# A decoder layer in one kernel: a table asked for early, weight loads moved, two accumulator banks changed, and every place in the hand-written order redrawn

## Chip, cores and metric

One Trainium2 chip, one core. The metric is device microseconds of one execution of the whole kernel; lower is better. The runs of the kernel before gave 617.83 us (median of 3, from 616.39 to 619.74).

## What is computed

Input `x` is 32 sequences of 128 tokens with 128 channels, `ctx_1024` is 32 contexts of 77 tokens. Three sublayers follow each other, each closed by a residual sum and a layer norm:

```python
x = _layernorm(x + attn(x))         # linear attention
x = _layernorm(x + xattn(x, ctx))   # softmax cross attention, 16 heads of 8
x = _layernorm(x + ffn(x))          # 16 experts 128 -> 256 -> 128, 4 chosen per token
# attn: q = gelu(x Wq + bq) + 0.21; k = gelu(x Wk + bk) + 0.21; v = x Wv + bv
#   z = 1 / (q . mean(k));  kv = rope(k)^T v per head;  out = rope(q) kv * z; then a norm of out + x
# ffn: hmid = gelu(x w1[e] + b1[e]);  sum over e of weight[e] * (hmid w2[e] + b2[e])
```

All 16 experts are computed for all tokens; the router's weights are zero for those not chosen.

## The kernel before

The 32 sequences go through in 8 groups of 4 (512 tokens). Most products are made of two half-precision parts (a high part, and a low part for the remainder), three products each; some are full fp32.

**Bodies.** The program of every engine is a row of bodies, each with 64 places (16 experts of 4). A body does three things at once, for three different groups: the expert layer of group f, the cross attention of group f+1 and the linear attention of group f+2, with the entry into cross attention (products of the context, the q of cross attention) behind it. The first body has only the linear attention of group 0, the second the cross attention of group 0 and the linear attention of group 1; the expert layer of group 0 starts with the third. Body 1 to body 5 are alike; body 6 has no linear attention, body 7 only experts.

**Order by hand.** Dictionaries (L86 to L136) give the place of each step on each engine: `PE_AT`, `ACT_AT`, `DVE_AT`, `POOL_AT` for bodies 1 to 7, `..._ZERO` and `..._ONE` for the third body and the linear attention of group 1, `..._FIRST` and `..._EARLY` for the first two. Each engine goes through the places in order; inside a place the order is that of the code. A place is no time: an engine whose next step waits for a semaphore stands there with all that is behind it. So the numbers fix nothing but the order on each engine. `PE_FILL0` and `PE_FILL1` name products on zeros that TensorE (PE) makes ahead of a step of the first two bodies (`fill`, L759).

**Steps of linear attention** (`linear`, per engine): `x_t` transposes of x, `xl` its low part, `q` products and gelu, `kv01` and `kv23` the k and v products of the first and second pair of sequences, `kv23` on ScalarE (ACT) the gelu of k, `k_rot` and `q_sin` the rotary products on VectorE (DVE), `k_rot` (kr, L502) and `q_rot` (qr, L507) their sums on GpSimd (POOL), `k_mean`, `kv`, `den`, `out`, `res`, then two norms (`norm1`, `norm2`, `x1`), whose power of -1/2 is on POOL (L488). TensorE's results of this sublayer all go into one bank, `bE`; so `kv01` waits for the gelu of q (L795), which reads `bE`, and `kv23` for the v of the first pair (L797).

**Steps of entry and cross attention**: `cx_t`, `v1`, `k`, `x1_t`, `q_x` (L840 to L864); then `scores` (16 heads, L924) and their maxima on DVE (L1245), `max_t` (L874), `scores_t` (L939), exp on ACT (L679, which needs another table than gelu), `values` (L962), `u_t` (L890), `pairs` on DVE (normalize, L1278 and L1281), `ao_t`, `wo` (L902), the norm and `x2_t` (L908). q and k of the scores go through DRAM to be spread over the rows (queue of SP, L361 to L393); `scores` waits for the last of these loads.

**Steps of the experts**: `first` (w1, L1001 to L1003) into `bH`, gelu (L716), `second` of expert e three experts later (w2, L1022 to L1026) into `bY`; the sum over experts is `combine` on DVE (L1372), and the next `second` waits for it. Experts 0, 4, 8, 12 are fp32 (L1026); the others have a high part (a cast, `high`, on DVE for experts 2, 6, 10, 14 at L1361, on ACT for the rest, L705) and a low part `low` on POOL (L540), which `second` waits for. The router's `logits` and `weights` stand at the start of a body.

**Weights** (`high_weights`, `low_weights`): ACT issues the loads of w1 (L594, 2 MB) and of w2 in four pieces (L611, `LOAD_W`), makes high parts and scaled copies (`HIGH_W`, L600 and L602), POOL the low parts (`LOW_W`, L531). The exps of group 0 wait for four low parts, its first gelu of the experts for all seven.

Of the kernel before, what the change touches and what calls it, by code (L numbers as in the profile page):

```python
# [26 lines left out]
P = 128  # L27
B = 4
# [29 lines left out]
def constants():  # L58
# [19 lines left out]
    for k, v in cols.items():  # L78
# [7 lines left out]
PE_AT = dict(x_t=3, q=7, kv01=8, kv23=22, k_mean=28, kv=32, den=35, out=36, cx_t=43, v1=46, x1_t=54, k=54,  # L86
             q_x=63, scores=(8, 8, 10, 12, 13, 14, 20, 20), max_t=26, scores_t=(29, 35, 39, 40), values=(39, 40,
             42, 42), wo=55, x2_t=62, logits=0, c_t=57, b2=62, first=3, next=0, second=0, u_t=(43, 45), ao_t=49)
ACT_AT = dict(x_t=3, q=5, kv23=25, cx_t=42, x1_t=54, k=55, q_x=63, max_t=27, scores_t=(32, 38, 39, 40), x2_t=62,
              weights=0, c_t=61, gelu=1, high=3, u=(40, 45), ao_t=52)  # L90
DVE_AT = dict(high=3, q=23, kv01=17, kv23=22, k_rot=26, k_mean=26, kv=31, den=33, out=33, norm1=37, norm2=41,
              x1=49, v1=47, k=57, q_x=63, scores=(5, 8, 9, 11, 15, 16, 20, 20), max=22, pairs=(42, 47), wo=55,
              x2=59, x2_t=61, logits=0, weights=3, cw=11, b2=61, combine=0, finish=51, q_sin=31, sums=31, xl=1,
              cw_hl=42)
POOL_AT = dict(x_beta=31, k_rot=22, q_rot=23, res=34, norm1=39, norm2=41, x1=21, x2=57, finish=27, low=2)

PE_FIRST = dict(x_t=0, q=14, kv01=21, cx_t=26, kv23=40, v1=46, k=52, k_mean=51, kv=52, den=56, out=58, x1_t=58,
                q_x=63)
PE_EARLY = dict(scores=(0, 0, 4, 5, 5, 5, 5, 5), max_t=7, scores_t=(9, 14, 21, 30), values=(17, 30, 32, 36),
                u_t=(39, 47), ao_t=51, wo=54, x2_t=63)  # L100
PE_ONE = dict(x_t=0, q=0, kv01=0, kv23=1, k_mean=6, kv=12, den=18, out=23, cx_t=35, v1=51, k=53, x1_t=63,
              q_x=63)
PE_ZERO = dict(x_t=0, q=1, kv01=6, kv23=9, k_mean=26, kv=29, den=30, out=31, cx_t=39, v1=44, x1_t=51, k=56,
               q_x=63, scores=(4, 5, 6, 8, 13, 13, 19, 20), max_t=23, scores_t=(27, 29, 34, 36), values=(33, 35,
               38, 39), wo=50, x2_t=63, logits=0, c_t=48, b2=52, first=2, next=0, second=2, u_t=(40, 45),
               ao_t=47)
ACT_FIRST = dict(x_t=0, q=15, cx_t=24, kv23=22, k=32, x1_t=63, q_x=63)
ACT_EARLY = dict(max_t=12, scores_t=(16, 16, 20, 39), u=(32, 40), ao_t=46, x2_t=63)
ACT_ONE = dict(x_t=0, q=0, kv23=8, cx_t=43, k=53, x1_t=55, q_x=62)
ACT_ZERO = dict(x_t=0, q=0, kv23=15, cx_t=41, x1_t=55, k=57, q_x=63, max_t=25, scores_t=(27, 29, 35, 37),  # L110
                x2_t=63, weights=1, c_t=51, gelu=3, high=3, u=(37, 41), ao_t=47)
DVE_FIRST = dict(q=4, kv01=0, kv23=5, v1=31, k_rot=8, k_mean=33, q_sin=11, k=53, kv=41, den=43, out=44,
                 norm1=57, norm2=57, x1=60, q_x=61, xl=0)
DVE_EARLY = dict(scores=(0, 0, 0, 0, 0, 0, 0, 9), max=12, pairs=(26, 27), wo=55, x2=61, x2_t=63)
DVE_ONE = dict(q=0, kv01=0, kv23=6, k_rot=14, k_mean=14, q_sin=16, kv=16, den=20, out=24, norm1=24, v1=34,
               norm2=26, k=38, x1=35, q_x=62, xl=0)
DVE_ZERO = dict(high=3, q=2, kv01=8, kv23=16, k_rot=25, k_mean=24, kv=27, den=29, out=29, norm1=31, norm2=38,
                x1=46, v1=45, k=56, q_x=63, scores=(4, 5, 10, 11, 11, 16, 18, 18), max=20, pairs=(43, 44),
                wo=53, x2=59, x2_t=62, logits=2, weights=3, cw=11, b2=58, combine=1, finish=45, q_sin=13,
                sums=35, xl=0, cw_hl=23)  # L120
POOL_FIRST = dict(x_beta=49, k_rot=0, q_rot=2, res=41, norm1=54, norm2=55)
POOL_EARLY = dict(x1=8, x2=53)
POOL_ONE = dict(x_beta=37, k_rot=29, q_rot=36, res=36, norm1=40, norm2=51)
POOL_ZERO = dict(x_beta=20, k_rot=21, q_rot=23, res=23, norm1=23, norm2=34, x1=0, x2=57, finish=16, low=2)
# [6 lines left out]
HIGH_W = (44, 56, 67, 68, 68, 76, 122)  # L131
LOW_W = (76, 78, 80, 80, 92, 96, 124)
SCALE_W = (119,)
LOAD_W = (8, 29, 45, 57)
W1_W = (6,)
ROWS_W = (17, 59)  # L136


def build(nc, A, consts, where, out):
    ctx = ExitStack()  # L140
    with ctx:  # L141
# [9 lines left out]
        def c_(name):  # L151
# [426 lines left out]
        def _(act):  # L578
# [176 lines left out]
        def _(pe):  # L755
# [17 lines left out]
            def linear(a, p):  # L773
# [17 lines left out]
                for j in range(2):  # L791
                    if p == at[("kv01", "kv23")[j]]:
                        fill(("kv01", "kv23")[j])
                        if j == 0:
                            since(pe, "qg", a + 1)  # L795
                        else:
                            since(pe, "v", 2 * a + 1)  # L797
                        for b in range(2):
                            o, tok = bE[:, b * 2 * P:(b + 1) * 2 * P], slice((2 * j + b) * P, (2 * j + b + 1) * P)
                            pe.matmul(o, xh[:, tok], wkvh[:, :, :], start=True, stop=False)  # L800
                            pe.matmul(o, xh[:, tok], wkvl[:, :, :], start=False, stop=False)
                            m = pe.matmul(o, xl[:, tok], wkvh[:, :, :], start=False, stop=True)
                        m.then_inc(s[("kv01_p", "kv23_p")[j]], 1)
# [276 lines left out]
        def _(dve):  # L1080
# [45 lines left out]
            def linear(a, p):  # L1126
# [368 lines left out]
```

## Time and profile before

| | us |
|---|---|
| median of 3 runs | 617.83 |
| span of the profiled execution | 616.8 |
| TensorE busy | 578.8 (94%) |
| VectorE busy | 445.3 (72%) |
| ScalarE busy | 405.0 (66%) |
| GpSimd busy | 314.0 (51%) |

The page gives the span of the profiled execution, 616.8 us from its first to its last instruction; its own time is not on record apart from it. The median of the timed runs is 1.0 us above that span. A row of the timeline gives start, length, engine, line, operation, written and read tiles, count, and in brackets the idle time before it and what ended it. A busy TensorE is not one at its peak, and its products overlap: a row's length is longer than what it costs when the next follows at once. Names in the profile leave buffer numbers out: `ps` is any bank, `g` any of the gelu buffers.

### The profile page before, as it was taken

The page shows a single profiled execution, that of the slowest core. Times are in us where ns is not written, and L with a number is a line of the kernel's source. Part 1 is how long each engine was busy: PE and PEld are TensorE (multiplying, and loading weights), DVE is VectorE, ACT ScalarE, POOL GpSimd, SP SyncE. Part 2 cuts the span into 40 slices and gives each one's busy share as a digit, 9 for nine tenths or more (in the row PEclk, how much of TensorE's full clock was granted, in tenths as well). Part 3 has the DMA queues.
Part 4 walks back from the last instruction along what each step waited for, and adds up shares of the span by engine and source line. Part 5 has one row for each costly group of instructions (what it writes and reads, how often), then busy time and mean ns, then how long its engine had stood idle before and what let it go on. Part 6 is the DMA issues. An engine that isn't in the chain of part 4 may idle for free. (4 is left out here: it accounts for less than half of the span.)

```text
span 616.8 us, 17220 instructions
## 1 busy us (share of the span) xinstructions
PE 578.8 (94%) x6780; PEld 414.5 (67%) x6780; DVE 445.3 (72%) x1504; ACT 405.0 (66%) x520; POOL 314.0 (51%) x199
## 2 busy tenths in 40 slices
PE   6798888999999999999999999999999988899994
PEld 2544644777677877777677767786677756585664
DVE  2467476758897888888887889788878886267456
ACT  1425754796659765886579666976588657866661
POOL 5165432646357444665357544834566536155553
PEclk9898997999999999999999999999999999899999
DMA  6540111010200030002100120003000110000000
GB/s 179 157 138 27 46 49 43 5 30 1 72 14 10 2 91 28 22 2 62 56 21 3 46 73 19 4 2 108 10 22 3 35 55 4 2 19 2 2 18 18
DMA packets 31607, 23.08 MB, mean 37 GB/s; under 512 B 2808, under 2 KB 30216, under 8 KB 31528
## 3 DMA queue, kind: packets, MB, share of 16 engines
q1 hardware_dynamic: 23801, 16.59, 9.2%
q10 hardware_dynamic: 7375, 4.97, 2.7%
q8 instruction: 54, 0.88, 0.6%
q0 software_dynamic: 352, 0.43, 0.4%
q14 instruction: 25, 0.20, 0.1%
HBM read 13.90 MB, written 5.46 MB: 31 GB/s over the span
## 5 line engine op out<-in xcount | busy, mean ns | idle before, releaser
L540 POOL TENSOR_TENSOR gl<-g,gh 128x1024 f16<-128x1024 f32 x96 | 204.1, 2135 | 176.3 <-ACT gh L705 104.3
L716 ACT ACTIVATE g<-ps,b 128x512 f32<-128x512 f32 x256 | 168.5, 686 | 91.8 <-PE ps L1003 90.4
L1372 DVE SCALAR_TENSOR_TENSOR acc<-ps,cw,acc 128x128 f32<-128x128 f32 x448 | 125.9, 344 | 67.6 <-PE ps L1024 50.9
L1022 PE MATMUL ps<-w2h,gh 128*128 128x128 f16 x768 | 133.6, 219 | 1.9 <-DVE acc L1372 1.5
L1024 PE MATMUL ps<-w2h,gl 128*128 128x128 f16 x768 | 133.4, 219 | 0.0
L1023 PE MATMUL ps<-w2l,gh 128*128 128x128 f16 x768 | 133.4, 219 | 0.0
L1001 PE MATMUL ps<-x2h,w1h 128*128 128x512 f16 x256 | 98.6, 385 | 4.8 <-ACT g L716 4.8
L1003 PE MATMUL ps<-x2h,w1l 128*128 128x512 f16 x256 | 98.0, 383 | 0.0
L1002 PE MATMUL ps<-x2l,w1h 128*128 128x512 f16 x256 | 98.0, 383 | 0.0
L1022 PEld LDWEIGHTS ps<-w2h,gh 128*128 128x128 f16 x768 | 75.1, 98 | 18.1 <-issue 10.8
L1023 PEld LDWEIGHTS ps<-w2l,gh 128*128 128x128 f16 x768 | 75.1, 98 | 5.4 <-issue 1.6
L1024 PEld LDWEIGHTS ps<-w2h,gl 128*128 128x128 f16 x768 | 75.1, 98 | 0.0
L705 ACT CAST gh<-g 128x1024 f16<-128x1024 f32 x64 | 66.9, 1045 | 1.1
L1026 PE MATMUL ps<-w,g 128*128 128x128 f32 x512 | 64.1, 278 | 0.0
L1026 PEld LDWEIGHTS ps<-w,g 128*128 128x128 f32 x512 | 60.2, 192 | 5.2 <-issue 3.7
L679 ACT ACTIVATE w_stage<-ps 77x2048 f32<-77x2048 f32 x32 | 60.0, 1874 | 4.3 <-PE ps L939 4.1
L1245 DVE TENSOR_REDUCE mx<-ps 128x8 f32<-128x616 f32 x64 | 48.6, 793 | 14.1 <-PE ps L924 14.0
L488 POOL TENSOR_TENSOR rstd<-ve,half_pow 128x4 f32<-128x4 f32 x31 | 31.8, 1025 | 46.4 <-DVE ve L1118 44.8
L1001 PEld LDWEIGHTS ps<-x2h,w1h 128*128 128x128 f16 x256 | 25.0, 98 | 32.2 <-ACT g L716 14.7
L1003 PEld LDWEIGHTS ps<-x2h,w1l 128*128 128x128 f16 x256 | 25.3, 99 | 30.9 <-issue 1.1
L762 PE MATMUL ps<-idle 128*128 128x512 f16 x143 | 37.0, 403 | 0.0
L1002 PEld LDWEIGHTS ps<-x2l,w1h 128*128 128x128 f16 x256 | 25.2, 99 | 14.4 <-issue 0.6
(189 smaller groups left out, 900.2 us busy)
## 6 DMA issues: line engine op xcount, KB each, us to landing
q_rep<-q_parts SPq DMA_DIRECT2D x24, 128.0 KB
x<-in_x SPq DMA_DIRECT2D x8, 256.0 KB, 3.6
w_stage<-in_L_ffn_w ACTq DMA_DIRECT2D x1, 2048.0 KB, 10.9
q_swap<-q SPq DMA_DIRECT2D x16, 128.0 KB, 2.1
q_parts<-qx SPq DMA_DIRECT2D x16, 128.0 KB, 2.1
k_rep<-k_parts SPq DMA_DIRECT2D x24, 77.0 KB
out<-fin SPq DMA_DIRECT2D x7, 256.0 KB, 2.5
g<-in_L_ffn_w ACTq DMA_DIRECT2D x6, 256.0 KB, 3.1
```

The source lines that it names most:

```text
L540: pool.tensor_tensor(gl[:, j % SPLIT_RING, :, :], g32[:, e % RING, :, :], gh[:, j % SPLIT_RING, :, :], ALU.subtract).then_inc(s["lo"], 1)
L679: act.activation(prob[:, b % 2, :].rearrange("p (r n) -> p r n", r=4), ps[0:CTX, 0:4, :], ACT.Exp, scale=float(HD) ** -0.5).then_inc(s["pr ...
L705: act.copy(gh[:, j % SPLIT_RING, :, :], g32[:, e % RING, :, :]).then_inc(s["hi"], 1)
L716: act.activation(g32[:, e % RING, h, :], bH[:, h, :], ACT.Gelu, bias=b1[:, e, h:h + 1], scale=1.0 / WS).then_inc(s["gelu"], 1)
L1001: pe.matmul(bH[:, h, :], wh, x2h[:, :], start=True, stop=False)
L1002: pe.matmul(bH[:, h, :], wh, x2l[:, :], start=False, stop=False)
L1003: pe.matmul(bH[:, h, :], wl, x2h[:, :], start=False, stop=True).then_inc(s["h_p"], 1)
L1022: pe.matmul(o, ghb, w2h[:, j, h, :], start=(h == 0), stop=False)
L1023: pe.matmul(o, ghb, w2l[:, j, h, :], start=False, stop=False)
L1024: m = pe.matmul(o, glb, w2h[:, j, h, :], start=False, stop=(h == HALF - 1))
L1026: m = pe.matmul(o, g32[:, e % RING, h, tok], w2[:, j, h, :], start=(h == 0), stop=(h == HALF - 1))
L1372: m = dve.scalar_tensor_tensor(out=(acc_all if e == E - 1 else acc)[:, b, :], in0=second_bank(f, e)[:, b * P:(b + 1) * P], scalar=cw[:, b, ...
```

## The change

It makes one very small gelu (one element, of `half_pow`, which gets a spare column) the first operation of ACT, so that the table of gelu is the first that is loaded. It moves the loads of w2 behind the gelus of q and k of group 0 (`LOAD_W` begins at place 34 instead of 8), and the load of w1 ahead of the first copy (`W1_W`). The k and v products of group 0 go into bank `bY` (first pair) and half of `bH` (second pair), those of group 1's second pair into half of `bH`, each without the wait on the gelu of q or on v; group 1's first pair stays in `bE` and keeps its wait. All places are redrawn; `PE_FILL0`, `PE_FILL1` and `FILL_START` stay.

```diff
+            act.wait_ge(s["i_ones"], 2)
+            act.activation(half_pow[0:1, B:B + 1], half_pow[0:1, 0:1], ACT.Gelu).then_inc(s["i_set"], 1)
             act.wait_ge(s["i_wt"], 1)
...
+        def keys_bank(a, j):
+            if isinstance(a, int) and a < 2:
+                return ((bY, bE)[a], bH[:, 1, :])[j]
+            return bE
...
-                        if j == 0:
-                            since(pe, "qg", a + 1)
-                        else:
-                            since(pe, "v", 2 * a + 1)
+                        if keys_bank(a, j) is bE:
+                            if j == 0:
+                                since(pe, "qg", a + 1)
+                            else:
+                                since(pe, "v", 2 * a + 1)
                         for b in range(2):
-                            o, tok = bE[:, b * 2 * P:(b + 1) * 2 * P], slice((2 * j + b) * P, (2 * j + b + 1) * P)
+                            o, tok = keys_bank(a, j)[:, b * 2 * P:(b + 1) * 2 * P], slice((2 * j + b) * P, (2 * j + b + 1) * P)
...
-LOAD_W = (8, 29, 45, 57)
-W1_W = (6,)
+LOAD_W = (34, 53, 55, 56)
+W1_W = (0,)
```

The orders that come out of the new places, where they differ in a way the prediction speaks of; `|` marks where the old order is on the left, the new one on the right:

```text
first body, DVE:   kv23, k_rot, q_sin, v1, k_mean, kv  |  kv23, v1, k_mean, k_rot, kv, q_sin
first body, PE:    q, kv01, cx_t, kv23, v1             |  cx_t, q, kv01, kv23, v1
second body, PE:   scores, k_mean, max_t, scores_t0, kv, scores_t1  |  scores, kv23, max_t, scores_t0, k_mean, kv, scores_t1
second body, PE:   cx_t, values3, u_t, v1, ao_t, k, wo, x1_t, q_x  |  values3, u_t, cx_t, v1, ao_t, k, x1_t, wo, q_x
second body, DVE:  pairs0, pairs1, v1                  |  pairs0, v1, pairs1
third body, PE:    first e1, scores00                  |  scores00, first e1
third body, PE end: second e12, q_x, x2_t              |  q_x, x2_t, second e12
third body, DVE end: b2, x2, combine e12, x2_t, q_x    |  x2, combine e12, b2, q_x, x2_t
bodies 1 to 5, PE: second e13, logits, x_t, first e0, first e1  |  second e13, logits, first e0, x_t, first e1
bodies 1 to 5, PE: first e7, k_mean, second e4, scores_t0, first e8, kv, second e5
                 | first e7, second e4, scores_t0, k_mean, first e8, kv, second e5
bodies 1 to 5, POOL: low e3, x1_bo, low e5, kr, qr, low e6  |  low e3, kr, qr, low e5, x_beta, x1_bo, low e6
bodies 1 to 5, DVE: k_rot, k_mean, high e6, combine e4, q_sin  |  k_rot, q_sin, high e6, combine e4, k_mean
```

## Rows read from the trace of the kernel before

**Rows 1.** The page: granted clock of TensorE in 40 slices, in tenths.

```profile
PEclk9898997999999999999999999999999999899999
```

**Rows 2.** Waits of PE from 160 to 490 us: us in total, times, longest.

```profile
PE ps L939 <- ACT w_stage L679: 2.7, 5, 0.6
PE ps L1001 <- ACT g L716: 1.1, 5, 0.4
```

**Rows 3.** Timeline of the first body, linear attention of group 0, all engines.

```profile
8.96 0.28 ACT L588 ACTIVATE wqh<-ps 128x128 f16<-128x128 f32 x1 [3.54 <-PE ps L770]
...
9.84 5.90 ACTq L611 DMA_DIRECT2D w<-in_L_ffn_w  x2
...
11.35 0.38 PE L790 MATMUL ps<-xl,wqh 128*128 128x512 f16 x1
...
15.83 1.28 ACT L631 ACT_TABLE_LOAD   x1 [5.84 <-issue]
...
24.98 1.64 POOL L502 TENSOR_TENSOR kr<-k_cos,k_sin 128x512 f32<-128x512 f32 x1 [12.19 <-DVE k_sin L1156]
...
30.00 1.16 PE L830 MATMUL ps<-kv,qr 128*128 128x128 f32 x8 [0.32 <-DVE den L1173]
...
39.88 1.12 DVE L1207 TENSOR_SCALAR x<-y,mv,rstd 128x128 f32<-128x128 f32 x4 [1.13 <-POOL rstd L488]
```

**Rows 4.** Timeline of the second body, cross attention of group 0, all engines.

```profile
51.51 5.03 DVE L1245 TENSOR_REDUCE mx<-ps 128x8 f32<-128x616 f32 x7
...
56.27 2.97 PE L762 MATMUL ps<-idle 128*128 128x512 f16 x7
...
59.95 0.40 PE L874 MATMUL ps<-ident,mx_hl 128*32 128x128 f16 x4
...
60.28 4.49 PE L762 MATMUL ps<-idle 128*128 128x512 f16 x20
...
67.11 0.42 PE L939 MATMUL ps<-q_rep,k_rep 32*77 32x128 f16 x16 [0.55 <-ACT w_stage L679]
...
79.04 1.21 PE L847 MATMUL ps<-xw,cx_t 128*77 128x128 f32 x8
...
79.59 0.42 DVE L1281 TENSOR_TENSOR ao<-ps,rden 128x256 f32<-128x256 f32 x1
...
82.08 1.05 PE L902 MATMUL ps<-xw,ao_t 128*128 128x128 f32 x8
```

**Rows 5.** Timeline of the third body: its start, and its end from 155 us.

```profile
96.79 0.68 PE L924 MATMUL ps<-k_rep,q_rep 32*128 32x77 f16 x16 [2.50 <-DMA q_rep<-q_parts]
...
155.25 2.02 PE L1026 MATMUL ps<-w,g 128*128 128x128 f32 x16
...
157.45 1.12 DVE L1372 SCALAR_TENSOR_TENSOR acc<-ps,cw,acc 128x128 f32<-128x128 f32 x4
...
159.37 0.69 DVE L1270 TENSOR_TENSOR x2l<-ps,x2h 128x512 f16<-128x512 f32 x1 [0.80 <-ACT x2h L687]
```

**Rows 6.** Timeline of body 3 from 318 to 326 us, DVE, POOL and PE.

```profile
318.19 0.75 DVE L1156 SCALAR_TENSOR_TENSOR k_sin<-kg,cst 128x256 f32<-128x256 f32 x2
...
319.00 0.68 DVE L1361 CAST gh<-g 128x1024 f16<-128x1024 f32 x1
...
321.70 0.68 DVE L1161 TENSOR_TENSOR q_sin<-q_swap,cst 128x512 f32<-128x512 f32 x1
...
319.02 1.78 POOL L502 TENSOR_TENSOR kr<-k_cos,k_sin 128x512 f32<-128x512 f32 x1 [3.81 <-DVE k_sin L1156]
322.52 1.27 POOL L507 TENSOR_TENSOR qr<-q_cos,q_sin 128x512 f32<-128x512 f32 x1 [1.72 <-issue]
323.75 2.14 POOL L540 TENSOR_TENSOR gl<-g,gh 128x1024 f16<-128x1024 f32 x1
...
323.11 0.22 PE L1022 MATMUL ps<-w2h,gh 128*128 128x128 f16 x1
```

**Rows 7.** Instructions of line L502 (kr): duration in ns, min/median/max.

```profile
L502 POOL TENSOR_TENSOR kr<-k_cos,k_sin x8: 1268/1774/1777, 25.0 to 452.4; 128x512 f32<-128x512 f32 x8
```

More of the change, by code:

```diff
@@ L81, in constants @@
     return np.ascontiguousarray(np.concatenate(list(cols.values()), axis=1), np.float32), where
[L86 to L97, printed above, removed]
-                q_x=63)
@@ L99 @@
[L99 to L124, printed above, removed]
+PE_AT = dict(x_t=3, q=8, kv01=16, kv23=21, k_mean=30, kv=32, den=35, out=36, cx_t=43, v1=47, x1_t=60, k=56,
+             q_x=62, scores=(8, 8, 10, 12, 13, 14, 20, 20), max_t=25, scores_t=(29, 35, 39, 40), values=(39, 40,
+             42, 42), wo=54, x2_t=61, logits=0, c_t=58, b2=63, first=1, next=0, second=0, u_t=(42, 48), ao_t=52)
@@ new lines @@
+ACT_AT = dict(x_t=4, q=10, kv23=26, cx_t=42, x1_t=59, k=56, q_x=63, max_t=28, scores_t=(32, 38, 39, 40),
+              x2_t=61, weights=3, c_t=59, gelu=1, high=3, u=(40, 44), ao_t=51)
+DVE_AT = dict(high=3, q=24, kv01=18, kv23=21, k_rot=26, k_mean=30, kv=30, den=31, out=33, norm1=39, norm2=43,
+              x1=45, v1=51, k=59, q_x=63, scores=(5, 8, 9, 11, 15, 15, 20, 20), max=22, pairs=(43, 46), wo=56,
+              x2=59, x2_t=62, logits=1, weights=4, cw=12, b2=63, combine=0, finish=51, q_sin=26, sums=32, xl=2,
+              cw_hl=39)
@@ new lines @@
+POOL_AT = dict(x_beta=23, k_rot=14, q_rot=15, res=27, norm1=35, norm2=37, x1=23, x2=53, finish=39, low=2)
+PE_FIRST = dict(x_t=4, q=20, kv01=29, cx_t=10, kv23=45, v1=49, k=51, k_mean=51, kv=52, den=53, out=58, x1_t=59,
+                q_x=63)
+PE_EARLY = dict(scores=(0, 0, 0, 0, 1, 2, 3, 7), max_t=9, scores_t=(10, 14, 17, 33), values=(16, 28, 35, 36),
+                u_t=(37, 44), ao_t=48, wo=56, x2_t=63)
+PE_ONE = dict(x_t=0, q=0, kv01=0, kv23=8, k_mean=11, kv=14, den=17, out=22, cx_t=48, v1=48, k=51, x1_t=55,
+              q_x=61)
@@ new lines @@
+PE_ZERO = dict(x_t=0, q=1, kv01=7, kv23=12, k_mean=21, kv=29, den=31, out=32, cx_t=41, v1=46, x1_t=51, k=55,
+               q_x=63, scores=(3, 5, 6, 8, 13, 13, 20, 20), max_t=23, scores_t=(27, 29, 34, 36), values=(34, 36,
+               37, 38), wo=49, x2_t=63, logits=1, c_t=49, b2=54, first=2, next=1, second=3, u_t=(39, 47),
+               ao_t=48)
+ACT_FIRST = dict(x_t=6, q=12, cx_t=11, kv23=13, k=22, x1_t=62, q_x=62)
+ACT_EARLY = dict(max_t=9, scores_t=(23, 29, 32, 35), u=(33, 39), ao_t=45, x2_t=63)
@@ new lines @@
+ACT_ONE = dict(x_t=2, q=3, kv23=13, cx_t=41, k=50, x1_t=52, q_x=58)
+ACT_ZERO = dict(x_t=1, q=2, kv23=17, cx_t=40, x1_t=62, k=58, q_x=63, max_t=22, scores_t=(27, 29, 35, 37),
+                x2_t=63, weights=4, c_t=50, gelu=3, high=3, u=(37, 43), ao_t=49)
+DVE_FIRST = dict(q=8, kv01=0, kv23=9, v1=12, k_rot=20, k_mean=17, q_sin=42, k=45, kv=33, den=48, out=50,
+                 norm1=56, norm2=58, x1=60, q_x=61, xl=0)
+DVE_EARLY = dict(scores=(0, 0, 0, 0, 0, 1, 3, 6), max=8, pairs=(27, 30), wo=47, x2=59, x2_t=63)
```

24 lines of the change are left out of this document (17 added, 7 removed).

## Prediction, made before the change was run

> **What bounds the kernel now.** I read the page first, then the busy time in stretches of 10 us, then who waited for whom, and last the timelines of the places where an order changes. TensorE's granted clock is near full but for a few slices, most of them in the first sixth [rows 1]. In the middle TensorE is the bound: from 160 to 490 us its two large waits come to under 4 us, 2.7 on an exp and 1.1 on the gelu of expert 0, five times each, once in each of the bodies 1 to 5 [rows 2]. Little can be won there, but whatever makes TensorE wait is paid in full, and five times over. The first 90 us are another thing: one chain of small steps, with products on zeros in between to keep TensorE busy. There an earlier start is worth something, if it comes through to the experts.
>
> **First body.** The last product of q begins at 11.35 and takes 0.38, but ACT was held until 15.74 by the issue of two loads of w2 (5.90), and then loaded the gelu's table (1.28) [rows 3]. Both go from this place: the gelu starts near 11.8 instead of 17.1. In banks of their own the k and v products no longer wait for it, but 12 and 5 products on zeros stay ahead of them (0.22 each, from 20 in 4.49 [rows 4]), so they end near 15 and 16.8. Then the new order takes something back: on DVE `k_rot` stands behind `v1` and `k_mean`, which TensorE reaches after more zeros. I lay `k_sin` to end near 21.9 and kr to start there, 3 us before the 24.98 of now [rows 3]. `q_sin` stands behind the mask of kv, so qr (1.27 [rows 6]) ends after `den` and holds `out` for 0.7 or so. `out` comes to 27.3, against 30.00 [rows 3]: 2.7 won. TensorE idles some 2 us ahead of kv, and where it had idled 2.50, in the third body, the clock of the slice fell to 0.7 and 16 small products took 0.68 [rows 1, 5]; if that happens here, 0.7 to 1.3 go back. The 42 products on zeros behind `out` (9.2 at 0.22, from 31.0 to 40.2) ended 0.8 before the x1 they fill up to (41.00 [rows 3]), so they hide that much and no more. First body: 1.4 to 2.7 won; I take 2.3. The early gelu and its table load cost nothing: ACT's first input comes at 8.96, after 3.54 idle [rows 3]. The load of w1 ahead of the first copy costs 0.1 to 0.2, counted in.
>
> **Second body.** Up to the maxima the shift stays. DVE then takes eight maxima in a row (0.72 each, from 5.03 for seven [rows 4]) with no k and v of group 1 in between, 0.8 won; and TensorE has `kv23` in place of seven slow products on zeros (2.97) and `k_mean`, so `max_t`, now at 59.95, is some 3.2 early [rows 4]. But `k_mean`, with seven products on zeros (1.5) and itself 0.9, now stands behind `scores_t0`. The second `scores_t`, now at 67.11, waited only for the exp, 2.3 after the first, which followed the zeros at 64.77 [rows 4]. In its new place it waits for `scores_t0`, zeros, `k_mean`, two more zeros and kv: 0.4 + 1.5 + 0.9 + 0.4 + 1.0 = 4.2. So 1.9 are lost, and some 1.3 remain. Moving `cx_t` behind `u_t` wins 0.4. Then `pairs1` is put behind `v1` on DVE: it has to wait for `cx_t`, its copy, the product (1.21) and the sum, and ends near 79.7, against 80.01 [rows 4]; and `x1_t` with its zeros stands ahead of `wo`. I lay `wo` to 81.8, against 82.08 [rows 4]. Of the lead-in's gain almost nothing is left: **the experts start 0.3 early; bounds 2.5 early (if the late steps cost nothing) and 1.0 late.** The weights' conversions lie beside this; the last low part is there some 1 us before the first gelu that needs it.
>
> **Third body, start.** `scores` of group 1 waits for its spread q until 96.79, after 2.50 idle [rows 5]. The load comes with the chain above, 0 to 0.9 earlier; but `first` of expert 1 (1.3), which stood ahead of the wait, stands behind it. I take 0, bounds minus 2 and plus 1.5.
>
> **Third body, end.** `second` of expert 12 moves behind `q_x` and `x2_t`, directly ahead of the next body's `second` of expert 13, which needs the sum of expert 12 (1.12). What hid that sum was the pair of steps that moved away. And on DVE x2's low part stands behind that sum and two other steps. The product would start at 156.7 instead of 155.25 and end at 158.6, the sum at 159.8, and after two steps of about 0.7 the low part (0.69) at 161.9, against 160.06 [rows 5]; `logits` and `first` wait for it. 1.8 lost, less the 0.5 of `x_t`, which goes behind expert 0: plus 1.3, bounds 0.8 and 2.0.
>
> **Bodies 1 to 5, their starts.** `x_t` goes between the products of experts 0 and 1 and covers the wait for the gelu, 1.1 over five bodies [rows 2]; with the sum of expert 13 ahead of `logits` it may be 0.5 in each. I take 0.4 and count it below.
>
> **Bodies 1 to 5, the low part of expert 5.** Here I put most of the cost. On POOL kr and qr move ahead of `low` of expert 5, which had been done long before. They can't start before DVE has made `k_sin`, at 318.94, and TensorE's `second` of expert 5 starts at 323.11 [rows 6]. From 318.94 POOL has kr, qr (1.27) and low (2.14) to do [rows 6]. With kr at its shortest, 1.27 [rows 7], that ends at 323.6: late even then. But kr took 1.78 where the cast of expert 6 ran beside it, and 1.64 in the first body [rows 6, 3], with a `q_sin` beside it; now it meets both, since `q_sin` (0.68) moves up between `k_rot` and the cast. I add both lengthenings, 0.5 and 0.4: kr 2.2, end at 324.5, TensorE 1.4 late. The start's 0.4 comes off: **plus 1.0 in each body, bounds 0 and 1.4; five times that is 5.0, and I take 4.5, as the waits on the exps may swallow a little.** Behind it on POOL x_beta, x1_bo and `low` of expert 6 end at about 329, just as TensorE gets there: no second stall. The wait before the third `scores_t` (2.7 in five [rows 2]) stays, because the gelu that holds that exp back shifts with TensorE. `scores_t0`, now ahead of `k_mean`, may wait 0.2 for the load of the maxima.
>
> The Trainium skill (SBUF — State Buffer, section Who interferes with whom) says that VectorE and GpSimd share one pair of ports, that a VectorE instruction with two SBUF inputs contends with GpSimd's reads, and that the loser blocks whole; by it kr waits out `q_sin` and perhaps the cast. The long kr rows agree with it. By the rule the sum is about the one I take; by the shortest kr alone it would be some 4.5 less.
>
> **Bodies 6 and 7** have no kr and keep the order of their ends; their earlier gelu of expert 0 gives 0.3 together.
>
> **The sum.** Minus 0.3, plus 0, plus 1.3, plus 4.5, minus 0.3: plus 5.2. On the profiled span of 616.8 that is 622.0; the median of the runs is 1.0 above that span, 617.83, and with the same 5.2 it becomes **623.0 us**, 620 to 626 for this case alone.
>
> **Rivals.** *The lead-in comes through and the bodies stay even.* `wo` isn't held by `v1` and `x1_t`, 2.3 arrive, and kr takes 1.27, so that each body loses 0.2 and the third's end 1.3: 617.83 - 2.3 + 1.0 + 1.3 = 617.8, and with half of it 615 to 620.9. For it: the last steps of the second body are many small terms, each uncertain by tenths. Against it: the median kr is 1.77, the shortest 1.27 [rows 7]. *Faster.* POOL is not late at all, because DVE reaches `k_rot` earlier in the new order than I think, and the third's end costs nothing; then the starts give 0.4 in seven bodies and the lead-in 2.3: 612.7. It decides where `k_sin` ends by 318.4, 0.5 earlier against TensorE, with kr undisturbed. Against it: nothing ahead of `k_rot` on DVE moves. *Slower still.* With the added idle time in each body TensorE's clock falls, as after the 2.50 in the third body [rows 1, 5]; 3 us at half speed cost 1.5 in each of five: 630. Against it: the waits of 0.6 in these bodies left the clock at full [rows 1, 2]. *Not what it says:* a copy behind the early gelu loads a table of its own, and the gelu another: 1.28 of the first body's 2.3 go back. No time in the forecast changes by more than that, so it has no chance of its own.
>
> **Chances.** Forecast 0.50, even 0.31, faster 0.11, slower still 0.08. About 0.5%, 3.1 us, is what a measurement can tell from no change. A tenth of the forecast's case ends under 620.9, and 0.02 of the even case under 614.7: slower 0.45 + 0.08 = 0.53, same 0.05 + 0.29 = 0.34, faster 0.13. The range leaves out the faster case and the slowest: 615.0 to 627.5.
>
> **What would show it.** In the profile after: the gelu of q near 12, its table load before 6; `out` near 27.5; `wo` near 82; a wait of TensorE on expert 12's sum at the end of the third body; and above all, in bodies 1 to 5, a wait of `second` on POOL's low part of expert 5, near 1 us, behind a kr of 2 us. If that wait is missing, the forecast is wrong.

## The result, and the profile after

The changed kernel takes 642.83 us (median of 4 runs, 641.79 to 645.61), the kernel before beside it 618.26 (616.39 to 619.74): 24.6 us more. The ratio on record for these runs is 1.0426, 95% interval 1.0385 to 1.0467; the two medians alone give 1.040, inside it. The forecast was 623.0, range 615.0 to 627.5. The side was right, the size nearly five times too small: 24.6 us lost instead of 5.2.

The profiled execution spans 640.0 us against 616.8. To see where the 23.2 lie I take one mark in each body, the start of ACT's copy of x2h, and subtract. This table is worked out from the starts of those copies.

| us | lead-in | third body | body 1 | bodies 2 to 5 | body 6 | rest |
|---|---|---|---|---|---|---|
| before | 88.45 | 70.30 | 65.47 | 266.19 | 64.89 | 61.50 |
| after | 99.73 | 72.88 | 69.69 | 270.03 | 66.29 | 61.38 |
| difference | 11.28 | 2.58 | 4.22 | 3.84 | 1.40 | -0.12 |

Half is in the lead-in, where the forecast had minus 0.3. The clock by slices, as in [rows 1], differs little:

```profile
PEclk9798986999999999999999999999999999899999
```

First the steps that came true. The timeline of the first body, answering [rows 3]:

```profile
4.15 1.28 ACT L594 ACT_TABLE_LOAD   x1 [4.15 <-issue]
...
11.78 0.69 ACT L639 ACTIVATE qg<-ps,bq 128x512 f32<-128x512 f32 x1 [0.67 <-PE ps L798]
...
21.51 1.26 POOL L508 TENSOR_TENSOR kr<-k_cos,k_sin 128x512 f32<-128x512 f32 x1 [5.59 <-DVE k_sin L1165]
22.82 1.16 PE L826 MATMUL ps<-v,kr 128*128 128x128 f32 x8 [2.09 <-POOL kr L508]
...
26.97 2.08 PE L839 MATMUL ps<-kv,qr 128*128 128x128 f32 x8 [0.32 <-DVE den L1182]
```

The table is loaded at 4.15, the gelu of q runs at 11.78, kr at 21.51, `out` begins at 26.97 instead of 30.00. The next rows are where it goes wrong: three places of the lead-in in the timeline of GpSimd (POOL) and VectorE (DVE). L537 makes the low parts of the weights.

```profile
37.69 4.20 POOL L537 TENSOR_TENSOR w1l<-w_stage,w1h 128x1024 f16<-128x1024 f32 x2
37.76 4.73 DVE L1216 TENSOR_SCALAR x<-y,mv,rstd 128x128 f32<-128x128 f32 x4 [1.13 <-POOL rstd L494]
...
78.97 2.13 POOL L537 TENSOR_TENSOR w2l<-g,w2h 128x1024 f16<-128x1024 f32 x1
79.03 3.01 DVE L1206 SCALAR_TENSOR_TENSOR y<-resg,rstd,x_beta 128x128 f32<-128x128 f32 x4
...
93.73 4.20 POOL L537 TENSOR_TENSOR w2l<-g,w2h 128x1024 f16<-128x1024 f32 x2
93.79 4.73 DVE L1274 TENSOR_SCALAR x2n<-y,mv,rstd 128x128 f32<-128x128 f32 x4 [1.12 <-POOL rstd L494]
```

x1 starts at 37.76, 2.1 earlier than in [rows 3], as forecast, but four instructions that took 1.12 now take 4.73. Each time GpSimd goes from the power (`rstd`) that VectorE waits for straight to a low part; VectorE begins some 0.06 us behind it and ends 0.6 to 0.9 after it. In the kernel before, y1 and x2n were short:

```profile
75.84 1.14 DVE L1197 SCALAR_TENSOR_TENSOR y<-resg,rstd,x_beta 128x128 f32<-128x128 f32 x4
...
86.59 1.12 DVE L1265 TENSOR_SCALAR x2n<-y,mv,rstd 128x128 f32<-128x128 f32 x4 [1.12 <-POOL rstd L488]
```

The three are 3.6 + 1.9 + 3.6 = 9.1 us longer, all on the chain. As x1 started 2.1 early, 13.4 are lost behind that start to make the 11.3; the other 4.3 lie in smaller pieces. `wo`, at 82.08 in [rows 4], comes at 89.30.

TensorE's waits from 172 to 512 us, bodies 1 to 5, answer to [rows 2] (us in total, times, longest):

```profile
PE ps L1031 <- POOL gl L546: 4.5, 5, 1.0
PE ps L948 <- ACT w_stage L687: 3.0, 5, 0.6
PE ps L933 <- DMA q_rep<-q_parts: 1.4, 2, 1.0
PE ps L1031 <- DVE acc L1381: 1.3, 1, 1.3
```

Body 3's timeline answers to [rows 6], and the instructions of L508 (ns, min/median/max) to [rows 7]:

```profile
338.02 2.25 POOL L508 TENSOR_TENSOR kr<-k_cos,k_sin 128x512 f32<-128x512 f32 x1 [8.73 <-DVE k_sin L1165]
340.23 1.27 POOL L513 TENSOR_TENSOR qr<-q_cos,q_sin 128x512 f32<-128x512 f32 x1
341.45 2.13 POOL L546 TENSOR_TENSOR gl<-g,gh 128x1024 f16<-128x1024 f32 x1
...
343.64 0.23 PE L1031 MATMUL ps<-w2h,gh 128*128 128x128 f16 x1 [0.96 <-POOL gl L546]
```

```profile
L508 POOL TENSOR_TENSOR kr<-k_cos,k_sin x8: 1257/2020/2250, 21.5 to 472.7; 128x512 f32<-128x512 f32 x8
```

The wait on the low part of expert 5 is there as forecast, 0.96 behind a kr of 2.25, and 4.5 in five. In body 2 alone kr took 1.27, and the wait was 0.72 (last section). The 1.3 on expert 12's sum is there too, and the wait on the gelu (1.1 in [rows 2]) is gone.

In the third body other small steps of VectorE are long:

```profile
110.33 1.60 DVE L1326 TENSOR_SCALAR dnm<-th 128x64 f32<-128x64 f32 x1
...
122.90 1.29 DVE L1244 TENSOR_SCALAR mx_hl<-mx 128x64 f16<-128x64 f32 x1
...
127.88 2.15 DVE L1353 SCALAR_TENSOR_TENSOR cw_hl<-cw,cw_hl 128x64 f16<-128x64 f32 x1
```

They take 0.19, 0.20 and 0.23 in the kernel before. TensorE waits there as follows (from 99.73 to 172.61 us), where the kernel before waits 2.5 on the spread q [rows 5] and 1.0 on the low part of x2:

```profile
PE ps L933 <- DVE mx L1254: 2.0, 3, 1.1
PE ps L883 <- DVE mx_hl L1246: 1.5, 1, 1.5
PE ps L796 <- DVE xl L1138: 1.5, 1, 1.5
PE ps L826 <- POOL kr L508: 1.4, 1, 1.4
```

### The profile page after: what moved, and what is told of

The parts are those of the page before. It is cut to its first block and busy times, and to the rows that moved or that the text cites. A ratio compares the mean times of both kernels' runs of the same rounds, so it can differ in the third digit from the quotient of the medians.

```text
span 640.0 us, 17220 instructions
## 1 busy us (share of the span) xinstructions
PE 582.0 (91%) x6780; PEld 420.2 (66%) x6780; DVE 468.1 (73%) x1504; ACT 404.1 (63%) x520; POOL 314.4 (49%) x199
## 5 line engine op out<-in xcount | busy, mean ns | idle before, releaser
L494 POOL TENSOR_TENSOR rstd<-ve,half_pow 128x4 f32<-128x4 f32 x31 | 33.3, 1073 | 75.0 <-DVE ve L1127 75.0
L508 POOL TENSOR_TENSOR kr<-k_cos,k_sin 128x512 f32<-128x512 f32 x8 | 14.6, 1822 | 67.8 <-DVE k_sin L1165 67.8
```

## Experiments

Each is timed beside runs of the kernel before on the same chip; the ratio is to those. What an experiment gave back of the changed kernel's time is a difference of medians from different chips, where the kernel before has medians from 616.5 to 618.3. Where a kernel has "the orders of" a body, the four tables of places of that body are taken over whole, and the diff shows the first line of one of them.

**1. The weights' conversions back at their old places, in the changed kernel.**

```diff
-HIGH_W = (34, 51, 54, 59, 75, 119, 126)
-LOW_W = (57, 61, 77, 84, 108, 120, 123)
+HIGH_W = (44, 56, 67, 68, 68, 76, 122)
+LOW_W = (76, 78, 80, 80, 92, 96, 124)
```

> The changed kernel with the places of the weights' conversions (high and low parts) of the kernel before; all else stays changed. Theory 'blocked': VectorE's x1, y1 and x2n took 4.73, 3.01 and 4.73 us instead of 1.12, 1.14 and 1.12 because GpSimd made low parts of the weights beside them. With the conversions elsewhere each takes about 1.1 again, x2h of group 0 comes near 90.6 us instead of 99.73, and the time falls by about 9 us, to about 634. Rival 'orders': the lead-in is late because of the order of the chain's steps, and the long x1, y1 and x2n only fill time in which the chain waits for something else: no more than 2 us come back, about 641.

Measured: 633.33, ratio 1.0251 (1.0196 to 1.0306); 9.5 less than the changed kernel. x2h of group 0 comes at 89.68. The timeline:

```profile
36.67 1.12 DVE L1216 TENSOR_SCALAR x<-y,mv,rstd 128x128 f32<-128x128 f32 x4 [1.13 <-POOL rstd L494]
...
86.00 2.92 DVE L1274 TENSOR_SCALAR x2n<-y,mv,rstd 128x128 f32<-128x128 f32 x4 [1.12 <-POOL rstd L494]
86.47 2.12 POOL L537 TENSOR_TENSOR w2l<-g,w2h 128x1024 f16<-128x1024 f32 x1 [0.50 <-ACT g L610]
```

x1 takes 1.12 again (y1 too, 1.14), and x2n meets one low part instead of two, which comes 0.47 behind its first instruction. "Blocked" holds, "orders" falls.

**2. The same cause put into the kernel before:** two low parts beside x1, all else untouched.

```diff
-LOW_W = (76, 78, 80, 80, 92, 96, 124)
+LOW_W = (57, 61, 80, 80, 92, 96, 124)
```

> The kernel before with one change: GpSimd's low parts of w1's first two quarters at the changed kernel's places, 57 and 61, directly behind the second power of the first body, so beside x1. Theory 'blocked': x1 (1.12 us in the kernel before) takes about 4.7, its end and all of the chain behind it come 3.6 later, and the time grows by about 3.6, to about 621.9, a little less if the low parts that follow come earlier than they were needed. Rival 'orders': x1 stays at 1.1 to 1.5 us and the time stays within 1 us of the kernel before.

Measured: 620.53 against 617.81, ratio 1.0052 (1.0023 to 1.0082). The timeline:

```profile
37.86 4.20 POOL L531 TENSOR_TENSOR w1l<-w_stage,w1h 128x1024 f16<-128x1024 f32 x2
37.93 4.72 DVE L1207 TENSOR_SCALAR x<-y,mv,rstd 128x128 f32<-128x128 f32 x4 [1.13 <-POOL rstd L488]
```

x1 takes 4.72 instead of 1.12, and by the medians 2.7 us of the 3.6 arrive at the end (1.4 to 5.1 by the interval).

**3. What the change is named for, alone:** early gelu, loads moved, own banks; every order and the conversions as before.

```diff
-LOAD_W = (8, 29, 45, 57)
-W1_W = (6,)
+LOAD_W = (34, 53, 55, 56)
+W1_W = (0,)
...
+            act.activation(half_pow[0:1, B:B + 1], half_pow[0:1, 0:1], ACT.Gelu).then_inc(s["i_set"], 1)
...
+        def keys_bank(a, j):
...
```

> The kernel before with the three things that the change is named for and nothing else: the early gelu for the table, the second weights' loads moved behind the gelus of q and k (and w1's load ahead of the first copy), own banks for the first k and v products. All orders, and the places of the weights' conversions, are those of the kernel before. Theory 'the idea pays, the redrawn places cost': x1 of the first body starts 2 to 4 us earlier than at 39.88, no DVE instruction there is longer than before, and the time falls by 2 to 4 us, to about 615. Rival 'given back': the second body, or the w1 conversions that come in its way, take all of it back, and the time is 617 to 619. A second rival: the loads of w2 that now lie between the first body's copies hold ACT, and the time is over 620.

Measured: 614.58 against 616.46, ratio 0.998 (0.9946 to 1.0014). x1 starts at 37.87, 2.0 earlier, and takes 1.11. The gain of 1.9 is at the lower end of the 2 to 4 expected and no more than the measurement can tell from none.

**4. The new lead-in without the moved conversions:** the changed kernel with the conversions and all later bodies' orders of before.

```diff
-LOW_W = (57, 61, 77, 84, 108, 120, 123)
+LOW_W = (76, 78, 80, 80, 92, 96, 124)
...
-PE_AT = dict(x_t=3, q=8, kv01=16, kv23=21, k_mean=30, kv=32, den=35, out=36, cx_t=43, v1=47, x1_t=60, k=56,
...
+PE_AT = dict(x_t=3, q=7, kv01=8, kv23=22, k_mean=28, kv=32, den=35, out=36, cx_t=43, v1=46, x1_t=54, k=54,
...
```

> The changed kernel's first and second body with all that the change is named for, but with the weights' conversions at the places of the kernel before, and with the orders of the third body and of bodies 1 to 6 of the kernel before. This is the prediction's lead-in without the cover that failed: minus 0.3. Theory 'blocked is all that went wrong in the lead-in': 617.5, x2h of group 0 near 88. Rival 'the new steps of the second body cost of themselves' (pairs1 behind v, x1_t ahead of wo, k_mean in the way): x2h of group 0 at 90 or later and 619.5 or more.

Measured: 616.88 against 616.46, ratio 1.0013 (0.9977 to 1.005). x2h comes at 91.74, where the rival had it, as x2n still meets a low part (it takes 3.88, and TensorE waits 5.0 for it), but the time is the theory's. The forecast's minus 0.3 for the lead-in fits this interval, and so does anything from 1.4 less to 3.1 more.

**5. The new orders of bodies 1 to 6, alone,** in the kernel before.

```diff
-POOL_AT = dict(x_beta=31, k_rot=22, q_rot=23, res=34, norm1=39, norm2=41, x1=21, x2=57, finish=27, low=2)
+POOL_AT = dict(x_beta=23, k_rot=14, q_rot=15, res=27, norm1=35, norm2=37, x1=23, x2=53, finish=39, low=2)
...
```

> The kernel before with the four orders of bodies 1 to 6 of the changed kernel and nothing else. The prediction's terms for these are plus 4.5 for bodies 1 to 5 and 0.2 less for body 6: 622. In the changed kernel bodies 3 to 6 are 0.6, 0.6, 0.8 and 1.4 us longer than before, bodies 1 and 2 4.2 and 1.9. Theory 'own orders': bodies 1 and 2 are as long as 3 to 5 here, all in all plus 4 to 5, 622 to 623, and the excess of bodies 1 and 2 in the changed kernel comes from the third body's lateness. Rival 'bodies 1 and 2 are long by their own orders': plus 8 to 9, 626.

Measured: 624.05 against 616.46, ratio 1.0111 (1.0063 to 1.0159). That is above the 622 to 623 of "own orders" and under the 626 of its rival, and the bodies decide. Against those of the kernel of experiment 3 (65.46, 66.42 for bodies 2 to 4, 66.45, 62.25; its body 3 took 67.34, with a wait of 0.7 on the spread q, and is put at 66.42 like its neighbours) bodies 1 to 6 are 0.84, 1.14, 0.63, 0.62, 1.28 and 2.18 longer: 4.5 for bodies 1 to 5. "Own orders" holds; the larger excess of body 1 in the changed kernel (4.2) comes with the third body's orders, with which it takes 68.73 even behind an unchanged lead-in (experiment 8).

**6. The low part of expert 5 first again,** in the changed kernel.

```diff
-POOL_AT = dict(x_beta=23, k_rot=14, q_rot=15, res=27, norm1=35, norm2=37, x1=23, x2=53, finish=39, low=2)
+POOL_AT = dict(x_beta=31, k_rot=22, q_rot=23, res=34, norm1=39, norm2=41, x1=21, x2=57, finish=27, low=2)
```

> The changed kernel with GpSimd's order of bodies 1 to 5 of the kernel before: low of expert 5 ahead of kr and qr again. The prediction's step: the five waits of TensorE on GpSimd's low part of expert 5 (4.5 us in the page of the changed kernel) go, and the time falls by about 4.5 us, to about 638.3. Rival: the wait goes but kr, now behind the low part and beside VectorE's casts, is late instead, and TensorE waits for kr in its place: 0 to 2 us come back, 641 to 643.

Measured: 652.45, ratio 1.0548 (1.0492 to 1.0604): 9.6 more, outside both. TensorE's longest wait in body 3, then rows of the timeline there:

```profile
PE ps L905 <- DVE ao L1290: 1.2, 1, 1.2
```

```profile
360.95 2.68 DVE L1351 TENSOR_SCALAR cw_hl<-cw 128x64 f16<-128x64 f32 x2
363.67 1.23 DVE L1353 SCALAR_TENSOR_TENSOR cw_hl<-cw,cw_hl 128x64 f16<-128x64 f32 x1
...
373.93 3.94 DVE L1216 TENSOR_SCALAR x<-y,mv,rstd 128x128 f32<-128x128 f32 x4
...
378.65 0.66 PE L905 MATMUL ps<-cst,ao 128*128 128x128 f32 x4 [1.24 <-DVE ao L1290]
```

The wait on the low part is gone. In its place two steps of VectorE are longer beside GpSimd's work: cw_hl takes 3.9, though it took 2.55 in the changed kernel already (0.5 in the kernel before); and `x1` (L1216) takes 3.94 beside two low parts, instead of 1.11. It stands just ahead of the second `pairs`, whose `ao` TensorE now waits for: 6.5 in bodies 1 to 5 together, which are 7.4 longer than in the changed kernel. That `x1` is the cause is read from these rows; no run moved it by itself. The lead-in of the profiled execution is longer too, at a lower granted clock (last section), and a part of the 9.6 may be that.

**7. The third body's old orders in the changed kernel, and 8. its new orders in the kernel before.**

```diff
-PE_ZERO = dict(x_t=0, q=1, kv01=7, kv23=12, k_mean=21, kv=29, den=31, out=32, cx_t=41, v1=46, x1_t=51, k=55,
...
+PE_ZERO = dict(x_t=0, q=1, kv01=6, kv23=9, k_mean=26, kv=29, den=30, out=31, cx_t=39, v1=44, x1_t=51, k=56,
...
```

> The changed kernel with the third body's four orders of the kernel before. In the changed kernel the third body and body 1 together are 6.8 us longer than before (2.6 and 4.2), with TensorE waiting for maxima, their halves, the low part of x, and kr in the third body and for expert 12's sum (1.3) in body 1. Theory 'orders of the third body': with the old orders these waits go, and about 6 us come back but for the 0.9 of expert 5 in body 1: about 637. Rival 'late arrival': the waits come from the longer lead-in and the late loads behind it, whatever the third body's order; only the 1.3 and 0.5 at the boundary come back, about 641.

> The kernel before with the third body's four orders of the changed kernel and nothing else. The prediction's term is plus 1.3 (bounds 0.8 and 2.0) for its end and 0 for its start: 619.1. Theory 'own order': VectorE's small steps on SBUF tiles (the halves of the maxima, the weights' first step, q_sin) come beside GpSimd's low parts and wait them out, TensorE waits for maxima, their halves, kr and the sum of expert 12, and the time grows by 5 to 7, to about 624. Rival 'late arrival': with the lead-in of before the waits of the start are not there, plus 1.3, 619.

Measured: 635.31, ratio 1.027 (1.0223 to 1.0317), so 7.5 back; and 628.16 against 616.46, ratio 1.0176 (1.0101 to 1.025), so 11.7 lost. "Late arrival" falls: the third body's own orders cost many times the forecast's 1.3. TensorE's waits in the third body of 8:

```profile
PE ps L924 <- DMA q_rep<-q_parts: 1.8, 1, 1.8
PE ps L788 <- DVE xl L1129: 1.7, 1, 1.7
PE ps L924 <- DVE mx L1245: 1.6, 2, 0.9
PE ps L874 <- DVE mx_hl L1237: 1.5, 1, 1.5
PE ps L817 <- POOL kr L502: 1.4, 1, 1.4
```

**9 to 15. Which of the third body's orders costs this?** All start from 8 or from the kernel before; the diffs are to 8 but for 15.

9, VectorE's and GpSimd's orders of before:

```diff
-POOL_ZERO = dict(x_beta=11, k_rot=25, q_rot=15, res=33, norm1=36, norm2=40, x1=14, x2=56, finish=0, low=3)
+POOL_ZERO = dict(x_beta=20, k_rot=21, q_rot=23, res=23, norm1=23, norm2=34, x1=0, x2=57, finish=16, low=2)
...
```

> The kernel before with the third body's orders of TensorE and ScalarE alone from the changed kernel; VectorE's and GpSimd's are those of before. With all four orders new, the time was 628.16 against 616.46, and four of VectorE's small steps had waited beside GpSimd's work: dnm 1.53 instead of 0.19, q_sin 1.18 instead of 0.69, mx_hl 1.30 instead of 0.20, the last of cw_hl 2.15 instead of 0.23, 4.9 us together. Theory 'blocked': these are short again, and what is left is the end of the body, where expert 12's sum is waited for (1.3 and 0.5): about 619. Rival 'TensorE's order': VectorE's lengthened steps lay beside other work, the time stays at 625 or more.

10, TensorE's second products one place earlier: in `PE_ZERO`

```diff
-second=3
+second=2
```

> The kernel before with the third body's four orders of the changed kernel, but with TensorE's second products one place earlier, as before, so that expert 12's stands ahead of q_x and x2_t again. The prediction's step 'the sum of expert 12 has lost its cover': the wait of 1.3 on expert 12's sum at the start of body 1 goes, and 1.3 to 1.8 come back of the 11.7 of the run with all four orders new: about 626.5. Rival: TensorE waits for the low part of x2 in its place, and nothing comes back, 628.

11, the logits ahead of q, in `PE_ZERO`:

```diff
-logits=1
+logits=0
```

> The kernel before with the third body's four orders of the changed kernel, but with the logits ahead of q on TensorE, as before. Theory 'new wait at the start': in the changed order q comes straight behind the transposes of x and TensorE waits 1.65 for x's low part; with the logits in between this goes, and 1 to 1.7 us come back of 11.7: about 626.8. Rival: the logits then wait for x2's low part (0.97 in the kernel before) and the spread q is late anyway, so nothing comes back.

12, GpSimd's order of before as in 9, and in `DVE_ZERO`:

```diff
-weights=10
+weights=3
```

> The kernel before with the third body's orders of the changed kernel for TensorE, ScalarE and VectorE, but GpSimd's order of before and VectorE's weights of the experts at their old place. Theory 'blocked': dnm, q_sin and mx_hl take 0.2, 0.7 and 0.2 again, TensorE's waits on the maxima and their halves (3.1) and on kr (1.4) shrink to under 1, and 3 to 4 us come back of 11.7: about 624.5. Rival: TensorE waits for other steps of VectorE in their place, under 1 us comes back, 627.5 or more.

13, the edits of 10, 11 and 12 together:

> The three edits together: logits ahead of q, TensorE's second products one place earlier, GpSimd's order and the place of the experts' weights of before; TensorE's, ScalarE's and VectorE's other orders of the third body stay new. If the three waits are the cause, 7 to 9 us of the 11.7 come back: 619 to 621. Rival 'TensorE's order itself': 623 or more.

14, TensorE's products of the experts, the logits and the first scores where they were, and 15, these four places alone, put into the kernel before (so the other way round, and with the other scores as before):

```diff
-scores=(3, 5, 6, 8, 13, 13, 20, 20), logits=1, next=1, second=3
+scores=(4, 5, 6, 8, 13, 13, 20, 20), logits=0, next=0, second=2
```

> The kernel before with the third body's four orders of the changed kernel, but with TensorE's products of the experts, the logits and the first scores at the places of before. Theory 'cover lost': 6 to 9 us of the 11.7 come back, 619 to 622. Rival: the other steps' places on the four engines cost as much without it, 625 or more.

> The kernel before with one edit in the third body: TensorE's products of the experts (first and second) and the logits one place later, and the first scores of group 1 one place earlier, as in the changed kernel; no other engine's order is changed. Theory 'cover lost': each step of group 1 now comes ahead of the products that covered its wait, and most of the 10 us of the third body and body 1 come with this alone: 622 to 626. Rival 'the new places of the other steps': under 3 us, 619 or less.

| | us | ratio (interval) | third body + body 1 |
|---|---|---|---|
| 3, old orders | 614.58 | 0.998 (0.9946 to 1.0014) | 131.9 |
| 8, all new | 628.16 | 1.0176 (1.0101 to 1.025) | 142.3 |
| 9 | 625.0 | 1.014 (1.0099 to 1.0181) | 141.5 |
| 10 | 625.98 | 1.0132 (1.009 to 1.0174) | 140.2 |
| 11 | 629.24 | 1.019 (1.0139 to 1.0242) | 145.8 |
| 12 | 628.75 | 1.0171 (1.0131 to 1.0211) | 142.4 |
| 13 | 629.15 | 1.0201 (1.0143 to 1.0259) | 141.3 |
| 14 | 628.15 | 1.0169 (1.0111 to 1.0228) | 141.3 |
| 15 | 626.99 | 1.0156 (1.0068 to 1.0245) | 145.1 |

In 11 and 15 the clock of the third body was granted at 0.93, in the others at 0.95 to 0.98 and in 10 at 1.00; by these shares and the length of the body, the last column of 11 and 15 is an estimated 2 to 4 us too long to compare, and that of 10 one or two too short. 9 and 10 came out lower, by 3.2 and 2.2 us, but no undo gave anything that the intervals can tell from nothing, and the one shift of 15 alone costs 9.2 us, nearly as much as all new orders together (0.7% to 2.4% by its interval). The waits show where the time goes. Here are TensorE's in the third body of 12, of 14 and of 15, in this order:

```profile
PE ps L921 <- DVE mx L1242: 4.1, 2, 2.1
PE ps L785 <- DVE xl L1126: 1.7, 1, 1.7
```

```profile
PE ps L1023 <- DVE acc L1369: 1.6, 1, 1.6
PE ps L998 <- ACT g L713: 1.2, 1, 1.2
PE ps L921 <- DVE mx L1242: 1.1, 2, 0.8
```

```profile
PE ps L921 <- DMA q_rep<-q_parts: 2.7, 1, 2.7
PE ps L893 <- DVE ao L1278: 2.6, 1, 2.6
PE ps L785 <- DVE xl L1126: 1.7, 1, 1.7
```

Where one wait is undone, others are there. In 9, dnm, q_sin, mx_hl and cw_hl were short again (0.19, 0.69, 0.20 and 0.23), and 141.5 us remained: the loss doesn't need VectorE's blocked steps, though the trace of 8 showed 4.9 us of them. In 11 the wait on xl (1.65) went and the spread q was waited for 3.3. So it is the third body's orders that cost 8 to 12 us, and each mixture of old and new that was run is late somewhere. Which steps cost them was not found: that stays open.

**16. Do the parts add up?** The changed kernel with the diffs of 1 and of 7.

> The changed kernel with two parts undone: the weights' conversions at the places of before and the third body's orders of before. Alone, these gave back 9.5 and 7.5 us of the changed kernel's 642.8. If the parts add up, what is left is the bodies' 6 to 7.6 and the lead-in's nothing: 623 to 625. If the cost of one was only uncovered by the other, it stays at 628 or more.

Measured: 627.57, ratio 1.016 (1.0121 to 1.0199), 2.6 above the range expected and under the rival's 628. The two undone parts gave 15.3 together, against 9.5 + 7.5 = 17.0 one by one; 11.0 over the kernel before are left.

**17, 18. A mended version.** The kernel of 4 with the conversions where I thought VectorE reads PSUM alone; 18 also has TensorE's expert 0 ahead of `x_t` in bodies 1 to 6.

```diff
-HIGH_W = (44, 56, 67, 68, 68, 76, 122)
-LOW_W = (76, 78, 80, 80, 92, 96, 124)
+HIGH_W = (34, 51, 54, 59, 68, 68, 68)
+LOW_W = (16, 74, 74, 74, 75, 75, 96)
```

and for 18, in `PE_AT`,

```diff
-first=3
+first=2
```

> What the change is named for, with the changed kernel's first and second body and the kernel before's later bodies, and the weights' conversions placed by what VectorE does beside them: the first low part in GpSimd's gap between qr and res of the first body, three behind x1_bo, two more straight behind them and the last between qr and res of the second body, where VectorE reads PSUM; none beside x1, y1 or x2n. Theory 'blocked': x1, y1 and x2n take 1.1 each, TensorE's wait of 5.0 on x2n falls to about 1, x2h of group 0 comes near 86 to 88, and the time is 612 to 613, 4 less than the same bodies with the conversions at the old places (616.88) and less than the idea alone (614.58). Rival: the chain then waits for something else, and the time is within 1.5 us of 616.9.

> The kernel of the run before in this call with one more edit: in bodies 1 to 6 TensorE puts the products of expert 0 ahead of x_t, as the changed kernel does. The prediction's step for the starts: the wait for the gelu of expert 0 goes, 0.2 to 0.4 in each body, 1 to 2.5 us less than without it. Rival: the split of x comes that much later and TensorE or VectorE waits for it further on, no difference.

Measured: 616.2 and 616.25 against 617.13, ratios 1.0004 (0.998 to 1.0028) and 0.9996 (0.9974 to 1.0017). The rival of each holds. x1 and y1 took 1.11 and 1.14, but x2n met GpSimd's x1_bo in place of a low part and took 2.04, so that TensorE's wait on it fell only from 5.0 to 3.2; and b_hl, 0.28 in the kernel of 4, took 2.17 beside a low part and held the low part of x up. I had moved the collision, not removed it. No version that was run beats the kernel before by more than the measurement can tell.

## Why the prediction was wrong

*First body, minus 2.3: right.* x1 starts 2.1 earlier, and the idle time ahead of kv (2.09) with a slower `out` behind it (2.08 instead of 1.16) came as written.

*Second body, minus 0.3 at `wo`: not contradicted.* With the conversions elsewhere y2, which follows `wo` and began at 83.18, begins at 82.60 (experiment 1) and 83.52 (experiment 4). The second `scores_t` comes 4.29 behind the first in both, where 4.2 was forecast. But executions of one lead-in differ by more than the 0.3.

*"The weights' conversions lie beside this": the step that failed, zero instead of 9.5.* A low part on GpSimd is no cover for VectorE. Its x1, y1 and x2n read SBUF and wait the low part out: 9.1 us by the rows, 9.5 by undoing it, 2.7 by putting two fifths of it into the kernel before. Three executions with the moved conversions have x2h of group 0 at 99.73, 102.64 and 106.38 (the changed kernel, experiments 7 and 6), three of the same lead-in with the old places at 89.68, 91.74 and 95.42 (1, 4 and 16): the two groups don't overlap. The Trainium skill (SBUF — State Buffer, section Who interferes with whom) says that instructions of two SBUF inputs contend with GpSimd's reads, that `tensor_scalar` may take the shared ports, and that the later one blocks whole. The traces agree: x1 (tensor_scalar) takes 4.73, y1 (two SBUF inputs) 3.01. The forecast applied this to kr, and not to the seven low parts, though the same diff moved them. A row that shows it was in the trace of before: a step of 16 columns takes 1.61 beside low parts, and 0.17 where none runs (experiment 2):

```profile
42.30 4.21 POOL L531 TENSOR_TENSOR w1l<-w_stage,w1h 128x1024 f16<-128x1024 f32 x2
...
44.94 1.61 DVE L1086 SCALAR_TENSOR_TENSOR rwl<-rw,rwh 128x16 f16<-128x16 f32 x1
```

*Third body, 0 at the start and 1.3 at the end: failed, 7.5 to 11.7.* The 1.3 is in the trace. Undoing it alone (experiment 10) took it from the start of body 1, but waits of 1.6 on the sum and 1.2 on the gelu of expert 0 stood in the third body in its place, and the 2.2 that came back can't be told from nothing. The start was wrong: q was put straight behind `x_t`, with the logits no longer between, and TensorE waited 1.65 for xl (experiment 8); I had looked at the scores alone. But the larger error was of method: two of the moved steps were priced, of more than fifty changed places in this body, and the rest were taken to cost nothing without a reason. What the runs put in place of 0 and 1.3 is 7.5 to 11.7 for the four orders together; which steps make it up stays open.

*Bodies 1 to 5, plus 4.5: right,* 4.5 in experiment 5, and with the kr forecast at 2.2 and measured at 2.25 in four of the five bodies. But the wait could not be bought back alone (experiment 6): with GpSimd's old order in the new orders of the others, two low parts lie beside the `x1` that the second `pairs` stands behind.

*Bodies 6 and 7, minus 0.3: wrong by some 2 us.* Body 6 is 2.2 longer in experiment 5; I counted only the gelu. There TensorE waits on the spread q (1.3) and mx_hl (0.8), which it didn't in experiment 3. With GpSimd's old order among the new ones (experiment 6) body 6 takes 62.24, and the excess is gone.

*The sum.* In the forecast's terms: lead-in 0, conversions 9.5, third body 7.5 to 11.7, bodies 1 to 5 4.5, body 6 2.2. That is 23.7 to 27.9, where 24.6 was measured. The fit is in part luck: with the conversions and the third body both undone (experiment 16) 11.0 stayed, where the other terms come to 6.7, and the intervals of these runs are 2 to 4 us wide to either side. The rival "slower still" had its price (630) from the clock in the bodies; there the clock stayed at full, and 642.8 came from none of the cases.

## What to carry to other kernels

Work moved to GpSimd's idle time is not free because GpSimd is idle: look at what VectorE does in the same microseconds, and price a VectorE instruction there of the kinds that were long here (two SBUF tiles, or a tensor_scalar on SBUF) at the rest of the GpSimd instruction. Not all are: the statistics of the norm, one SBUF tile each, took their 0.87 beside an x_beta too. When places are redrawn for a whole schedule, price each moved step or widen the range by what the trace shows the tightest body to lose; a few named moves are no bound. And undo parts by whole bodies: half-undone orders were as slow as the changed ones.

## What the runs showed of the hardware that was not expected

The one that comes first keeps its own length and the other grows. A low part that came 0.07 earlier than x1 keeps its 2.1, and x1 grows. With kr and q_sin both cases are in one trace. In body 3 q_sin begins at 337.86 and keeps its 0.68, and kr, 0.16 behind it, takes 2.25. In body 2 q_sin waits for its load, kr comes first and keeps its 1.27, and q_sin grows:

```profile
270.90 1.27 POOL L508 TENSOR_TENSOR kr<-k_cos,k_sin 128x512 f32<-128x512 f32 x1 [8.74 <-DVE k_sin L1165]
271.13 1.59 DVE L1170 TENSOR_TENSOR q_sin<-q_swap,cst 128x512 f32<-128x512 f32 x1 [0.31 <-DMA q_swap<-q]
```

Who waits is not always next. In body 3 the cast begins at 338.46, behind kr but before q_sin has ended; it keeps its 0.69, and kr, 1.26 long by itself, ends 1.12 behind it. And of two low parts issued back to back each holds up one instruction: the first of x1's four takes 2.13, the second lasts until the second low part is over, and the last two take 0.3 each.

The same lead-in took 99.73 us in the profiled execution of the changed kernel and 106.38 in that of experiment 6, whose orders differ only in bodies 1 to 6. The stretches from 10 to 45 us of the changed kernel and of 6, with the granted clock third from the end:

```profile
10.00:45.00 35.00, 28.86 (x142) 16.54 (x142) 18.35 (x49) 13.31 (x19) 15.07 (x14) 0.90 0.54 155
```

```profile
10.00:45.00 35.00, 29.23 (x132) 17.04 (x132) 17.32 (x47) 12.62 (x18) 12.31 (x12) 0.80 0.55 156
```

The mean grant was 0.90 in one and 0.80 in the other, with the same orders. Why, no run shows. With the old lead-in orders and conversions, executions at 88.45 to 94.57 us were seen, so that a difference of a few microseconds in a lead-in with idle gaps can't be read from one pair of profiles; the profile before was at the fast end of its own spread.
